# Layer 0 of a routed feed-forward gathers by an inverted order; its residual is written by accumulating scatters; later routing runs one step sooner

## The edit

Layer 0 no longer scatters. Its ranks are taken over all 16 tiles at once, VectorE turns them into places in the sorted order, and one-hot products on TensorE invert the order into token numbers. The normalised rows are stored in token order in one transfer on the ACT queue, and layer 0 gathers from that table. Twelve region clears are issued by SyncE behind attention, four more within layer 0. The state after the scan is stored straight into the output, and the last layer's scatters accumulate onto it, with no residual gathers. In later layers the parts are split 4, 3, 3, 3, 3, and logits, maxima, choices, ranks and places each come one or two steps sooner.

```diff
-    PARTS = [(0, 4), (4, 8), (8, 11), (11, 14), (14, 16)]
+    PARTS = [(0, 4), (4, 7), (7, 10), (10, 13), (13, 16)]
...
+        def nth_placed(r, b):
+            return b + 1 + (r - 1) * len(PARTS)
+        def rank_bank(b):
+            return banks[2] if b == len(PARTS) - 1 else banks[5]
...
+            def clear_region(e):
+                sp.dma_start(region[e * N:(e + 1) * N, :].rearrange("(p k n) d -> p k (n d)", p=P, k=4),
+                             zero_rows[:].unsqueeze(1).broadcast_to([P, 4, 4 * ROW])) \
+                    .then_inc(s["region_cleared"], 16)
...
+            sp.wait_ge(s["zeros_ready"], 1)
+            sp.wait_ge(s["x_updated"], NT)
+            for e in range(E - 4):
+                clear_region(e)
             sp.wait_ge(s["x2_ready"], 4)
-            sp.dma_start(x2_rows.rearrange("(t p) d -> p t d", p=P), xs[:]).then_inc(s["x2_stored"], 16)
+            sp.dma_start(out_t, xs[:]).then_inc(s["x2_stored"], 16)
+            sp.wait_ge(s["xT_mm"], NT // 2)
+            for e in range(E - 4, E):
+                clear_region(e)
             sp.wait_ge(s["x2_stored"], 16)
...
-                    if t == 0:
-                        pool.wait_ge(s["source_ready"], 2 * layer + 1)
-                        pool.wait_ge(s["scattered"], (layer + 1) * 16 * NT)
+                    if t == 0 and layer == 0:
+                        pool.wait_ge(s["source_ready"], 1)
+                        pool.wait_ge(s["rows_stored"], 16)
+                    elif t == 0:
+                        pool.wait_ge(s["source_ready"], 2 * layer)
+                        pool.wait_ge(s["scattered"], layer * 16 * NT)
                     elif t >= 4:
-                        if t == 4:
-                            pool.wait_ge(s["source_ready"], 2 * layer + 2)
+                        if t == 4 and layer > 0:
+                            pool.wait_ge(s["source_ready"], 2 * layer + 1)
                         pool.wait_ge(s["xT_mm"], layer * NT + t - 3)
                     g.indirect_dma_start(
-                        out=xin[:, t, :], out_offset=None, in_=region,
+                        out=xin[:, t, :], out_offset=None, in_=token_rows if layer == 0 else region,
                         in_offset=bass.IndirectOffsetOnAxis(ap=source_i[:, t:t + 1], axis=0)) \
...
                 for t in range(NT):
-                    pool.wait_ge(s["y_ready"], (L - 1) * PIECES + t)
-                    g.indirect_dma_start(
-                        out=yrows[0][:, t, 0:D], out_offset=None, in_=x2_rows,
-                        in_offset=bass.IndirectOffsetOnAxis(ap=token_i[:, t:t + 1], axis=0)) \
-                        .then_inc(x2_gathered[t], 16)
-                for t in range(NT):
                     pool.wait_ge(s["out_row"], t + 1)
                     g.indirect_dma_start(
                         out=out_rows, out_offset=bass.IndirectOffsetOnAxis(ap=token_i[:, t:t + 1], axis=0),
-                        in_=yrows[0][:, t, 0:D], in_offset=None).then_inc(s["out_scattered"], 16)
+                        in_=yrows[0][:, t, 0:D], in_offset=None, compute_op=ALU.add).then_inc(s["out_scattered"], 16)
                 pool.wait_ge(s["out_scattered"], 16 * NT)
...
-            pool.wait_ge(s["region_cleared"], 16 * E)
-            scatter_rows(0)
             for layer in range(L):
                 gather_rows(layer)
                 if layer + 1 < L:
                     carry_ids(layer)
+                    if layer == 0:
+                        pool.wait_ge(s["region_cleared"], 16 * E)
                     scatter_rows(layer + 1)
                 else:
...
-                    clear_region(t - 1)
-                if last:
...
+            act.wait_ge(s["gates_ready"], 1)
+            a.dma_start(token_rows.rearrange("(t p) d -> p t d", p=P), yrows[1][:]).then_inc(s["rows_stored"], 16)
...
-                        for b in ending(i - 20):
+                        for b in ending(i - 19):
                             exponentials(layer + 1, b)
...
+            def ranks_at_once():
+                def blocks(a, z):
+                    return banks[5][:, a * E:z * E]
+                for k in range(NT):
+                    if k % 4 == 0:
+                        pe.wait_ge(s["oh_ready"], nth_part(0, k // 4))
+                    hot = ohb[:, experts(k, k + 1)]
+                    mm(blocks(k + 1, NT + 1).rearrange("p (k e) -> p k e", e=E), onesb[:],
+                       hot.unsqueeze(1).broadcast_to([P, NT - k, E]), start=(k == 0), stop=False)
+                    last = mm(blocks(k, k + 1), trib[:], hot, start=False, stop=(k == NT - 1))
+                last.then_inc(s["rank_mm"], 1)
+            def invert():
+                for k in range(NT):
+                    if k % (NT // 2) == 0:
+                        pe.wait_ge(s["inv_in"], k // (NT // 2) + 1)
+                    last = mm(banks[4][:, 0:2 * NT], ohr[:, k, :],
+                              carried[:, k, :, :].rearrange("p v j -> p (v j)"), start=(k == 0), stop=(k == NT - 1))
+                last.then_inc(s["inv_done"], 1)
...
-            for q in range(4):
-                stay_warm(banks[7], 2)
-                ranks(0, q)
-            stay_warm(banks[7], 40)
+            stay_warm(banks[7], 4)
+            ranks_at_once()
+            stay_warm(banks[7], 16)
+            invert()
+            stay_warm(banks[7], 12)
...
-                    if routes and 0 <= i - 19 < NT - 2:
-                        logits_y(i - 19)
+                    if routes:
+                        for b in ending(i - 20):
+                            ranks(r, b)
...
-                    if routes:
-                        for b in ending(i - 21):
-                            ranks(r, b)
+                    if routes and 0 <= i - 18 < NT - 1:
+                        logits_y(i - 18)
...
-                    logits_y(NT - 2)
                     transpose_y(NT - 1)
                     stay_warm(banks[7], 2)
                     logits_y(NT - 1)
-                    ranks(r, 3)
-                    stay_warm(banks[7], 6)
                     ranks(r, 4)
...
+            def weigh_at_once():
+                link(v.tensor_reduce(out=sm[:], in_=by_expert(ex[:]), axis=AX, op=ALU.add))
+                link(v.reciprocal(sm[:], sm[:]))
+                dve.wait_ge(s["ids_ready"], 1)
+                v.scalar_tensor_tensor(yrows[1][:, :, GATE], mx[:], 0.5, sm[:], ALU.mult, ALU.mult) \
+                    .then_inc(s["gates_ready"], 1)
...
+            def find_tokens():
+                dve.wait_ge(s["rank_mm"], 1)
+                link(v.tensor_tensor_scan(ends[:], ones[:, 0:E], banks[5][:, NT * E:(NT + 1) * E], 0.0,
+                                          ALU.mult, ALU.add))
+                link(v.tensor_tensor(starts[:], ends[:], banks[5][:, NT * E:(NT + 1) * E], ALU.subtract))
+                link(v.tensor_tensor(by_expert(rk[:]), by_expert(banks[5][:, 0:NT * E]), over_k(starts[:], NT),
+                                     ALU.add))
+                link(v.tensor_tensor(rk[:], rk[:], ohb[:], ALU.mult))
+                link(v.tensor_reduce(out=place[:], in_=by_expert(rk[:]), axis=AX, op=ALU.add))
+                link(v.tensor_copy(place_i[:], place[:]))
+                v.tensor_scalar(row_i[:], place_i[:], P - 1, None, ALU.bitwise_and)
+                link(v.tensor_scalar(tile_i[:], place_i[:], P.bit_length() - 1, None, ALU.logical_shift_right))
+                v.tensor_tensor(oht[:], iota_r[:, 0:NT].unsqueeze(1).broadcast_to([P, NT, NT]),
+                                tile_i[:].unsqueeze(2).broadcast_to([P, NT, NT]), ALU.is_equal) \
+                    .then_inc(s["oht_ready"], 1)
+                dve.wait_ge(s["oht_ready"], 1)
+                for n in range(2):
+                    v.tensor_tensor(carried[:, :, n, :], oht[:],
+                                    vals[:, :, n:n + 1].broadcast_to([P, NT, NT]), ALU.mult)
+                for half in range(2):
+                    a = slice(half * NT // 2, (half + 1) * NT // 2)
+                    v.tensor_tensor(ohr[:, a, :], iota_r[:].unsqueeze(1).broadcast_to([P, NT // 2, P]),
+                                    row_i[:, a].unsqueeze(2).broadcast_to([P, NT // 2, P]), ALU.is_equal) \
+                        .then_inc(s["inv_in"], 1)
+                link(v.tensor_tensor(ends_cmp[:], over_e(sorted_pos[:], NT), over_k(ends[:], NT), ALU.is_ge))
+                dve.wait_ge(s["inv_done"], 1)
+                inv = banks[4][:, 0:2 * NT].rearrange("p (v j) -> p v j", v=2)
+                link(v.tensor_copy(token[:], inv[:, 0, :]))
+                v.tensor_tensor(source_i[:], inv[:, 1, :], token[:], ALU.add).then_inc(s["source_ready"], 1)
             def begin_layer(layer):
-                link(v.tensor_tensor(counts[:], banks[5][:, NT * E:(NT + 1) * E], region_at[:], ALU.subtract))
-                v.tensor_scalar(shift[:], counts[:], -1.0, float(N), ALU.mult, ALU.add)
```

(95 more changed lines are left out.)

## What the kernel has to compute

```python
def _unipool_layer(xt, router, W1, W2):
    logits = xt @ router
    probs = softmax(logits, axis=-1)
    w = max(probs, axis=-1)
    idx = argmax(probs, axis=-1)
    def body(acc, params):
        w1, w2, i = params
        h = silu(xt @ w1) @ w2
        sel = where(idx == i, w, 0.0)
        return acc + sel[:, None] * h
    # scanned over the 16 experts, starting at zeros
...
x = x + cross_attention(layernorm(x), ctx, mask)
x = x + scan_block(layernorm(x))
x = x + four_layers(layernorm(x))      # _unipool_layer with routers[0..3], same W1, W2
```

## Baseline

| what | before |
|---|---|
| median of 3 runs | 570.46 us (568.99 to 575.48) |
| profiled execution | 570.59 us, span 568.8 us |
| TensorE / VectorE / ScalarE / GpSimd busy | 84% / 59% / 52% / 38% |
| granted clock 207 to 217, 217 to 227, 227 to 240 us | 0.85, 0.66, 0.74 |
| TensorE busy in 217 to 227 us | 0.02 us |
| the ACT queue (the 16 clears) | 17.30 MB, 8.5% of 16 engines' span |
| GpSimd scatters into the table (line 360) | 64 of 0.96 us each |
| GpSimd gathers out of the table (line 374) | 64 of 0.96 us each |

### One profiled run, no edit

The page is one execution under the profiler, slowest core; times in us unless marked ns, Lnnn a source line. Parts: engine busy times, 40 slices in busy tenths (PEclk is TensorE's granted clock), DMA queues, the critical chain, the costliest instruction groups (busy, mean ns, idle before and its releaser), DMA issues.

```text
span 568.8 us, 16616 instructions
## 1 busy us (share of the span) xinstructions
PE 478.5 (84%) x5917; PEld 407.1 (72%) x5917; DVE 334.9 (59%) x928; ACT 293.5 (52%) x785; POOL 213.9 (38%) x267
## 2 busy tenths in 40 slices
PE   1579989999877882999998799998699998699990
PEld 1357768777646541999984699995599986399990
DVE  3367777877757770354566465567466466465671
ACT  1187667667755500565651466561366663166650
POOL 8233313321011056540045641036552025555773
PEclk9999999999999977799999799999799999899996
DMA  5585765753300211110011110001110001111110
GB/s 139 152 278 174 238 202 201 220 202 155 156 2 1 74 39 43 44 31 1 2 36 44 40 39 2 2 21 49 43 35 12 2 20 35 43 40 40 52 52 28
DMA packets 30078, 42.49 MB, mean 75 GB/s; under 512 B 5552, under 2 KB 23344, under 8 KB 27952
## 3 DMA queue, kind: packets, MB, share of 16 engines
q10 hardware_dynamic: 2304, 17.30, 8.5%
q1 hardware_dynamic: 22576, 13.38, 8.0%
q0 software_dynamic: 5120, 10.76, 6.3%
HBM read 17.70 MB, written 23.72 MB: 73 GB/s over the span
## 4 chain that ended last, share of the span: by engine, by line
PE 65%; DVE 9%; POOL 9%; issue 7%; ACT 5%; DMA 3%; ACTq 0%; DVEq 0%; POOLq 0%
PE bank L892 20%; PE bank L875 19%; PE bank L694 6%; POOL expert_rows L360 5%; PE bank L675 5%; PE bank L653 3%; DVE ppT L1008 2%; DMA xin<-expert_rows,source_i 2%; DMA expert_rows<-yrows,place_i 2%; PE bank L864 2%; PE bank L812 1%; PE bank L647 1%; PE bank L634 1%; PE bank L623 1%; PE bank L843 1%
## 5 line engine op out<-in xcount | busy, mean ns | idle before, releaser
L1224 DVE SCALAR_TENSOR_TENSOR pp<-pp,bank 128x512 f32<-128x512 f32 x124 | 85.2, 687 | 115.2 <-ACT pp L582 115.2
L892 PE MATMUL bank<-w,pp 128*128 x992 | 137.0, 282 | 4.1 <-issue 2.0
L875 PE MATMUL bank<-vm,ppT 128*128 x992 | 138.8, 285 | 0.0
L892 PEld LDWEIGHTS bank<-w,pp 128*128 128x128 f32 x992 | 122.3, 194 | 8.1 <-issue 6.5
L875 PEld LDWEIGHTS bank<-vm,ppT 128*128 128x128 f32 x992 | 127.0, 200 | 0.1
L360 POOL DMA_INDIRECT expert_rows<-yrows,place_i x64 | 62.2, 972 | 156.8 <-DVE place_i L1154 140.6
L582 ACT ACTIVATE pp<-bank 128x512 f32<-128x512 f32 x124 | 74.2, 598 | 88.0 <-PE bank L875 87.8
L570 ACT COPY ppT<-w 128x512 f32 x124 | 76.6, 618 | 28.9 <-DVE piece_tile L1187 27.3
L374 POOL DMA_INDIRECT xin<-expert_rows,source_i x64 | 61.2, 957 | 53.6 <-PE bank L864 36.5
L466 ACT ACTIVATE pp<-bank,nmax 128x128 f32<-128x128 f32 x256 | 67.8, 424 | 0.0
L748 PE MATMUL bank<-trib,onesb 128*128 128x512 bf16 x226 | 54.5, 394 | 0.0
(11 more groups left out here) (180 smaller groups left out, 628.3 us busy)
## 6 DMA issues: line engine op xcount, KB each, us to landing
expert_rows<-yrows ACTq DMA_DIRECT2D x16, 1056.0 KB, 5.1
w<-in_L_ffn_W_dram SPq DMA_DIRECT2D x32, 256.0 KB, 5.4
cx<-in_ctx_dram SPq DMA_DIRECT2D x16, 128.0 KB, 5.0
x_rows<-xs SPq DMA_DIRECT2D x1, 1024.0 KB, 5.0
expert_rows<-yrows,place_i POOLq DMA_INDIRECT x64, 2.3
xin<-expert_rows,source_i POOLq DMA_INDIRECT x64, 2.5
xs<-in_x_dram SPq DMA_DIRECT2D x1, 768.0 KB, 6.7
xs<-in_x_dram SPq DMA_DIRECT2D x1, 256.0 KB, 3.0
```

The lines of the kernel that those rows point to most:

```text
L875: last = mm(banks[2 + j % 2][:, c * P:(c + 1) * P], w1_piece[:, j % 2, c * P:(c + 1) * P], xT[:, ds(tile_of[j] * P, P)], start=True, stop= ...
L892: last = mm(banks[6 + j % 2][:, 0:D], hh[:, j % 2, c * P:(c + 1) * P], w2[:, ds(e * FF + c * P, P)], start=(c == 0), stop=(c == FC - 1))
L1224: v.scalar_tensor_tensor(hh[:, j % 2, :], th[:, j % 2, :], 1.0, banks[2 + j % 2][:, :], ALU.add, ALU.mult).then_inc(s["h_ready"], 1)
```

## A guess before measuring

It took the kernel, where the change acts first, to be bound by DMA issue on GpSimd, not TensorE. Sum: 570.5 - 13 (layer 0 start) - 1 (clock) - 7 (boundaries) - 2 + 1 (end) = 548.5 us; predicted 549, range 541 to 557.

## Timing with the edit

Slower: a run takes 1.4% more time than it did.

| | before | after |
|---|---|---|
| median, 10 runs each | 572.7 us (568.99 to 580.04) | 579.78 us (575.15 to 582.08) |
| ratio, 95% interval | | 1.0135 (1.0099 to 1.0172) |
| profiled execution | 570.59 us, span 568.8 | 575.95 us, span 574.2 |

The change made the kernel 1.35% slower, where 549 us had been forecast. The ratio leaves out executions that took over 1.5% longer than the fastest of the same kernel, here two of the kernel before, so it is not the quotient of the medians.

What follows compares the result with a forecast made beforehand.

Steps and rivals of the forecast that it cites:

- Layer 0 begins about 13 us sooner: Before layer 0: with its sixteen scatters taken out, sources near 210.5 us, pieces near 213 us, so 13 us gained.
- 2.3 us at each of three boundaries, 7 us: At the three later layer boundaries: six scatters remain instead of eight, saving 2.3 us each, 7 us together.
- routing sooner: Layers 1 to 3, routing one step sooner: six scatters remain at each boundary instead of eight, 7 us gained together.
- some added queueing: At each later boundary: a small deduction from 2 x 1.26 us, leaving 2.3 us saved.
- The clears could hold the store up for a few microseconds: Before layer 0: twelve clears from about 163 us take 36 us or longer, and could delay the store a few microseconds.
- GpSimd's backlog at the end goes, 2 us; accumulating writes give 1 us back: At the end: the scatter backlog goes with the residual gathers, gaining 2 us; accumulating writes cost 1 us.

## Afterwards

### Why the prediction was wrong

It forecast 549 us and the kernel took 579.78. The main cause is a cost that the sum did not have: in the routed steps VectorE chooses and weighs a part before it accumulates the piece just multiplied, and TensorE's next transposition waits for that accumulation. The 15 later intervals (piece steps) of a routed layer, those in which the next layer's routing is worked in between, grew from 36.6 to about 46.8 us, 30.5 us over three layers. With only VectorE's order put back in the changed kernel, it took 557.15 us. With only the new order put into the kernel before, that took 599.56 us against 571.69.

Point by point:

- **"Layer 0 begins about 13 us sooner."** Right, and more. The first transposition ran at 211.1 us instead of 227.3, since the last choice, the inversion and the store all ended earlier than estimated, and attention ended 3 us sooner. The clock was higher too (1.00 from 217 to 240 us, where 0.66 and 0.74 were granted before), so the first accumulation came 17.8 us sooner.
- **"2.3 us at each of three boundaries, 7 us."** They shrank by 10.0 us, and the forecast had only part of the reason. Eight scatters before left without a pause, so GpSimd's issue was the bound. After, three of the six are out early, GpSimd idles 3.29 us, and the last three wait for their places: from the last accumulation to the last scatter 8.2 us instead of 10.3 at the first boundary. Another 1.2 us there come from the stretch from the first gather to the next accumulation, with a granted clock of 1.00 instead of 0.67, which the forecast did not have. But the step of the prediction that failed is that it took the effect of routing sooner from the boundary alone: what was moved into the steps was priced only as "some added queueing", 0.2 us a boundary. The diff shows the new place of the choice, and the chain through the routed steps was never followed. One choice and weighing is seven operations, 1.6 us, between VectorE's operation on the hidden layer and the accumulation that TensorE's transposition waits for. In the step shown, VectorE was done with the hidden layer at 261.30 us and accumulated a product finished at 260.37 only at 263.21.
- **The clock made it worse.** Shortly after such a wait a product of eight matmuls took 2.04 us instead of 1.14, and the granted clock of the routed stretch was 0.93 instead of 1.00. With VectorE's order put back it was 1.00 again. Of the 7.2 us that this order costs layer 0 (47.0 against 39.8), the clock can account for 3.3 at most (a mean of 0.93 over 47.1 us is 6.6 us at the lower of its two levels, 1.2 GHz, and half of that is lost); the rest is waiting. The same code at a clock of 1.00, once, in the run with plain writes at the end, took 44.0 us for a routed stretch, which puts the clock near 3 us and the waiting near 4. TensorE's waits for the accumulation in layer 0's stretch fell from 6.8 to 0.4 us when VectorE's order was put back.
- **The gain of routing sooner is nothing even without the fault.** With VectorE's order put right, the steps cost 10.6 us more than the old ones and the boundaries 9.8 us less. With the routing of layers 1 to 3 as before and the rest of the change kept, the kernel took 555.51 us. So the gain that the change holds, 15.7 us between the spans of the two profiled executions (568.8 and 553.1), comes nearly all from the start of layer 0, 18.0 us less the 4 us of the clears there; the end gives 1.4 us of it.
- **"The clears could hold the store up for a few microseconds."** The store landed in 6.9 us, before it was needed. What was missed are the four clears within layer 0: while they ran, three steps took 2.9 us instead of 1.9, and the first 15 intervals 32.5 us instead of 28.4. With all 16 clears ahead of the state's store these were 28.4 us, but then the store of the token rows took 14.4 us, and the kernel 586.85 us.
- **"GpSimd's backlog at the end goes, 2 us; accumulating writes give 1 us back."** The net of 1 us was near (1.5), by luck, since the terms were not. An accumulating issue takes 1.55 us instead of 0.96, so the 16 leave 1.86 us apart and stay a backlog: the last leaves 3.5 us after its row is ready (567.64 against 564.18). With plain writes, which leave the residual out, the end took 6.5 us instead of 10.7.

VectorE carries out its work in program order, so whatever is placed ahead of an accumulation delays it. The Trainium skill says so on the page "DVE: scalar operands, raw-bit mode, write accounting and state across instructions", section "5. Flops that outlive an instruction": "The DVE's queue is one in-order queue". This case's trace agrees: in the step shown, the accumulation whose operand was ready at 260.37 us started 2.84 us later, behind the hidden layer's operation until 261.30 and the choice after it.

While the four clears in layer 0 ran, waits stood before the first operation that uses a table entry of the piece: on TensorE and ScalarE step after step, on VectorE once (0.46 us at 226.87). The timeline of the changed kernel:

```profile
230.54 1.15 PE L933 MATMUL bank<-w,pp 128*128 x8 [0.47 <-issue]
...
231.19 0.62 ACT L587 COPY ppT<-w 128x512 f32 x1 [0.49 <-issue]
```

Each of these operations follows a load of an entry of the piece table into a register. With the clears gone from there, no wait of this kind is left in the waits of layer 0's first 15 intervals. That the register load itself is what grows was not measured apart. The operations kept their durations (0.62 us for the copy, 1.15 for the product). The Trainium skill, on the page "SBUF — State Buffer", section "SBUF: two separate sides", says that engine ports and DMA ports cannot contend with each other; for the arithmetic the trace agrees with that, while it does not explain the 0.5 us waits between operations.

### What to carry to other kernels

When an operation is moved earlier in a pipelined step, follow what now stands behind it on the same in-order engine, and who waits for that: a gain at the end of a stage is bought by every step of the stage. Put the result that another engine waits for first, and the bookkeeping of the next stage behind it. Price each piece of a compound change by its own stretch; here the start of layer 0 gained 17.8 us and hid most of a fault of 30.5.

### What was not expected of the hardware

- An accumulating indirect write of 128 rows costs GpSimd 1.55 us to issue and 3.3 us to land; a plain one 0.96 and 2.2 us.
- With the DMA engines 0.86 busy (227 to 240 us), TensorE and ScalarE showed waits of about 0.5 us between operations that the profile puts down to issue, though the operations themselves kept their durations. Moving the clears away removed them; that the register loads are what waits is not shown.
- Two stores on different queues are not apart: with 1.1 MB clears and another store in flight a 1.1 MB store took 14.4 us; in the changed kernel, where no other large transfer was left when it was issued, 6.9.
